# Moving the cast and the copy of the products from VectorE to ScalarE in the coefficients' stage

### What is the reference?

```python
count = jax.ops.segment_sum(ones, seg, num_segments=2 * R * n).reshape(2 * R, n, 1)   # R = 9
cnt = jnp.maximum(count, 1.0)
for r in range(R):
    for inv in (0, 1):
        s = r + R * inv
        msum = agg[s] @ W[s] + count[s] * b[s]
        hidden = 2.0 * (hidden + msum) / cnt[s]
...
deg = jax.ops.segment_sum(jnp.ones_like(dst, dtype=x.dtype), dst, num_segments=n)
```

### What was edited?

VectorE's one block of products is parted in two. `scan(i)` ends with the scan, `pieces(i)` has the rest and now stands after `select(i-1)`. ScalarE casts the upper piece and copies the whole products (18 columns); in its program this `cast(i-1)` stands between the second and the third copy of turn(i). The second mask product becomes a `max` on the 18 columns that the mask kept; the others are zeroed once.

```diff
-                V.tensor_scalar(mask[:, 1, :].rearrange("p (b k) -> p b k", k=KK),
-                                iota[:, 0:KK].unsqueeze(1).to_broadcast([P, GB, KK]), 0.0, None, ALU.is_equal)
+                V.memset(sc0[:, 1, :], 0.0)
...
-                def products(i):
+                def scan(i):
                     v.wait_ge(counted, i + 1)
                     cnt = ps_c[:, i % 2, 0:GB * KK]
...
-                    V.scalar_tensor_tensor(sc0[:, 0, :], cnt, 1.0, mask[:, 0, :], ALU.max, ALU.mult)
-                    ins = V.scalar_tensor_tensor(sc0[:, 1, :], cnt, 1.0, mask[:, 1, :], ALU.max, ALU.mult)
+                    firsts = lambda a: a.rearrange("p (b k) -> p b k", k=KK)[:, :, 0]
+                    V.tensor_scalar(firsts(sc0[:, 1, :]), firsts(cnt), 1.0, None, ALU.max)
+                    ins = V.scalar_tensor_tensor(sc0[:, 0, :], cnt, 1.0, mask[:, :], ALU.max, ALU.mult)
                     link(ins)
                     v.sem_inc(c_free, 1)
-                    link(V.tensor_tensor_scan(pr[:, :], sc0[:, 0, :], sc0[:, 1, :], 0.0, ALU.mult, ALU.add))
-                    if i >= 2:
-                        v.wait_ge(look_ps, 2 * (i - 1))
-                    V.tensor_copy(pself[:, blocks], pr[:, :].rearrange("p (b k) -> p b k", k=KK)[:, :, KK - 1])
-                    link(V.tensor_copy(pcs[:, i % 2, 0, :], pr[:, :]))
+                    if i >= 1:
+                        v.wait_ge(whole_sb, i)
+                    V.tensor_tensor_scan(pr[:, :], sc0[:, 0, :], sc0[:, 1, :], 0.0, ALU.mult, ALU.add).then_inc(scanned, 1)
+
+                def pieces(i):
+                    v.wait_ge(cast_sb, i + 1)
                     link(V.tensor_tensor(rest[:, :], pr[:, :], pcs[:, i % 2, 0, :], ALU.subtract))
                     link(V.tensor_copy(pcs[:, i % 2, 1, :], rest[:, :]))
                     V.tensor_tensor(pcs[:, i % 2, 2, :], rest[:, :], pcs[:, i % 2, 1, :], ALU.subtract).then_inc(pcs_ready, 1)
...
                 for i in range(NG_ + 2):
                     if i < NG_:
                         build(i)
                     if 1 <= i <= NG_:
-                        products(i - 1)
+                        scan(i - 1)
                     if i >= 2:
-                        ins = select(i - 2)
-                link(ins)
+                        select(i - 2)
+                    if 1 <= i <= NG_:
+                        pieces(i - 1)
...
+                def cast(i):
+                    act.wait_ge(scanned, i + 1)
+                    if i >= 2:
+                        act.wait_ge(look_ps, 2 * (i - 1))
+                    C.activation(pcs[:, i % 2, 0, :], pr[:, :], ACT.Copy).then_inc(cast_sb, 1)
+                    C.activation(pself[:, i * GB:(i + 1) * GB], pr[:, :].rearrange("p (b k) -> p b k", k=KK)[:, :, KK - 1], ACT.Copy) \
+                        .then_inc(whole_sb, 1)
+
                 for i in range(NG_):
                     for q, (o, w) in enumerate(TURNS):
                         act.wait_ge(turned, i * 4 + q + 1)
                         if q == 0 and i >= 2:
                             act.wait_ge(look_ps, 2 * (i - 1))
                         C.activation(hot_t[:, i % 2, o * P:(o + w) * P], ps_t[:, q % 2, 0:w * P], ACT.Copy).then_inc(t_sb, 1)
+                        if q == 1 and i >= 1:
+                            cast(i - 1)
+                cast(NG_ - 1)
```

More of the change, by code:

```diff
@@ L1992, in build_scales @@
         w4 = t("w4", [P, NSP, PER], BF16)
-        mask = t("mask", [P, 2, GB * KK])
+        mask = t("mask", [P, GB * KK])
         hot_p = t("hot_p", [P, 2, P, GT], BF16)
@@ L2027, in build_scales @@
         hot_ready, hot_used = sem("hot_ready"), sem("hot_used")
+        picked, scanned, cast_sb, whole_sb = sem("picked"), sem("scanned"), sem("cast_sb"), sem("whole_sb")
         counted, c_free, turned, t_sb = sem("counted"), sem("c_free"), sem("turned"), sem("t_sb")
@@ L2137, in _ @@
                 V.tensor_copy(f(identb), f(ident))
-                V.tensor_scalar(mask[:, 1, :].rearrange("p (b k) -> p b k", k=KK),
-                                iota[:, 0:KK].unsqueeze(1).to_broadcast([P, GB, KK]), 0.0, None, ALU.is_equal)
-                V.tensor_scalar(mask[:, 0, :].rearrange("p (b k) -> p b k", k=KK),
+                V.memset(sc0[:, 1, :], 0.0)
+                V.tensor_scalar(mask[:, :].rearrange("p (b k) -> p b k", k=KK),
                                 iota[:, 0:KK].unsqueeze(1).to_broadcast([P, GB, KK]), 0.0, None, ALU.is_gt)
@@ L2219, in select @@
                     V.tensor_reduce(psel4[:, strips, :].rearrange("p s c -> p (s c)"), prod4[:, i % 2, :, :], AX.X, ALU.add)
-                    return V.tensor_reduce(psel[:, strips], prod[:, i % 2, :, :], AX.X, ALU.add)
+                    V.tensor_reduce(psel[:, strips], prod[:, i % 2, :, :], AX.X, ALU.add).then_inc(picked, 1)
                 for i in range(NG_ + 2):
@@ L2225, in _ @@
                     if 1 <= i <= NG_:
-                        products(i - 1)
+                        scan(i - 1)
                     if i >= 2:
-                        ins = select(i - 2)
-                link(ins)
+                        select(i - 2)
+                    if 1 <= i <= NG_:
+                        pieces(i - 1)
+                v.wait_ge(picked, NG_)
+                v.wait_ge(whole_sb, NG_)
                 V.tensor_scalar(deg[:, :], deg[:, :], 1.0, None, ALU.add).then_inc(deg_ready, 1)
```

### What does the profiler show before the change?

The page is one execution under the profiler, slowest core; times in us unless marked ns, Lnnn a source line. Parts: engine busy times, 40 slices in busy tenths (PEclk is TensorE's granted clock), DMA queues, the critical chain, the costliest instruction groups (busy, mean ns, idle before and its releaser), DMA issues. The chain is left out here.

```text
span 3444.9 us, 90805 instructions
## 1 busy us (share of the span) xinstructions
PE 2975.5 (86%) x27040; PEld 1853.9 (54%) x27068; DVE 2577.1 (75%) x7869; ACT 1780.2 (52%) x5112; POOL 2051.0 (60%) x2081
## 2 busy tenths in 40 slices
PE   5684849839999999997899999999799998898887
PEld 4573638825555555554455555555455555455554
DVE  4647979957777777875788888888755554788887
ACT  3240014414444444443677777777633333688777
POOL 0077720047666766663776667667377776666664
PEclk9999965569999999998999999999899999899999
DMA  0000030036666656665455555555466665677776
GB/s 16 1 3 2 2 103 2 3 86 177 171 169 169 172 167 167 174 175 138 122 149 148 144 146 147 144 146 145 111 163 177 176 177 155 183 203 203 196 201 170
DMA packets 342363, 456.79 MB, mean 133 GB/s; under 512 B 83868, under 2 KB 311893, under 8 KB 341717
## 3 DMA queue, kind: packets, MB, share of 16 engines
q1 hardware_dynamic: 276405, 333.18, 31.0%
q0 software_dynamic: 65824, 121.94, 16.8%
HBM read 317.78 MB, written 136.92 MB: 132 GB/s over the span
## 5 line engine op out<-in xcount | busy, mean ns | idle before, releaser
L2836 PE MATMUL r_ps_h<-r_sel,r_y 128*128 128x384 bf16 x2620 | 737.8, 332 | 36.5 <-DVE r_y L2617 32.0
L2726 ACT ACTIVATE r_y<-r_yt,n_rw 128x128 f32<-128x128 f32 (+1 forms) x1310 | 440.1, 392 | 527.6 <-DVE r_yt L2596 207.4
L2549 POOL DMA_INDIRECT r_xg<-in_x,n_idx x524 | 519.9, 992 | 240.1 <-issue 235.5
L2549 POOL DMA_INDIRECT r_xg<-dram_h,n_idx x524 | 506.7, 967 | 219.7 <-issue 212.1
L2836 PEld LDWEIGHTS r_ps_h<-r_sel,r_y 128*128 128x128 bf16 x2620 | 257.8, 98 | 379.4 <-DVE r_y L2617 187.7
L3006 POOL DMA_INDIRECT k_xg<-dram_hs,n_gi x328 | 316.2, 964 | 195.8 <-PE k_ps_h L3213 92.7
L2836 PE MATMUL r_ps_h<-r_sel,r_yr 128*128 128x384 bf16 x1310 | 432.1, 330 | 0.0
L3006 POOL DMA_INDIRECT k_xg<-dram_x,n_gi x328 | 320.8, 978 | 140.1 <-issue 94.9
L2609 DVE TENSOR_SCALAR r_sel<-n_iota,n_rw 128x384 bf16<-128x384 f16 x1310 | 387.8, 345 | 0.0
L1555 POOL DMA_INDIRECT dram_slots<-b_recs,b_rowi x196 | 215.0, 1097 | 225.5 <-DVEq L1679 163.4
L2615 DVE TENSOR_TENSOR r_yr<-r_y 128x384 f32<-128x384 f32 (+1 forms) x524 | 253.3, 483 | 98.2 <-ACT r_y L2726 78.6
(11 more groups left out here) (382 smaller groups left out, 6438.8 us busy)
## 6 DMA issues: line engine op xcount, KB each, us to landing
r_xin<-in_xt SPq DMA_DIRECT2D x131, 192.0 KB, 2.5
r_cb<-dram_crow SPq DMA_DIRECT2D x131, 192.0 KB
dram_h1t<-r_hc SPq DMA_DIRECT2D x131, 192.0 KB, 2.5
dram_h<-r_outb SPq DMA_DIRECT2D x131, 192.0 KB
r_xin<-dram_h1t SPq DMA_DIRECT2D x131, 192.0 KB, 2.5
dram_x<-r_outb SPq DMA_DIRECT2D x131, 192.0 KB
k_xin<-dram_x SPq DMA_DIRECT2D x131, 192.0 KB
dram_hs<-k_outb SPq DMA_DIRECT2D x131, 192.0 KB
```

The source lines that it names most:

```text
L2549: G.indirect_dma_start(to_, None, gathered[0:sh.N, :], bass.IndirectOffsetOnAxis(ap=at, axis=0)) \
L2726: ins = C.activation(y[0:n, q, c, :], yt[0:n, q % 2, c, :], ACT.Copy, scale=at_of(rw, j)[0:n, TILES + c:TILES + c + 1])
L2836: ins = M.matmul(acc, piece, sel[:, h, c, :], start=False, stop=c == last_tile and k == 2)
```

### What were the times without the change?

| what | value |
| --- | --- |
| median of 3 runs | 3441.41 us (3434.63 to 3442.63) |
| the profiled execution | 3446.62 us, span 3444.9 us |
| first build of the stage starts, on VectorE | 494.70 us |
| in 500 to 680 us, share busy | VectorE and TensorE above 90% |
| from 560 to 660 us, mean of one on VectorE: deg (L2196) | 320 ns |
| the same: mask products (L2197, L2198), each | 486 and 485 ns |
| the same: scan (L2201) | 833 ns |
| the same: 18-column copy (L2204), cast of the upper piece (L2205) | 176 and 321 ns |
| the same: rest (L2206), middle piece (L2207), lower piece (L2208) | 496, 329, 496 ns |
| the same: picking (L2213, L2216, L2219, L2220) | 451, 491, 453, 480 ns |
| ScalarE's copies (L2278): 1024 columns and 768 columns | 1024 and 805 ns |
| look-ups of a pass (L2321, L2327): 602.68 to 605.58, and 611.41 to 613.84 | 2.90 and 2.43 us |
| granted TensorE clock in 602.50 to 609.30, and in 611.30 to 613.80 | 0.50 and 1.00 |

### Faster or slower?

The kernel now needs 0.80% more time.

The changed kernel takes 3465.3 us (median of 5, 3458.0 to 3468.24) against 3434.63 us for the kernel before in the same runs (median of 5, 3421.4 to 3442.63). The ratio over the runs is 1.0080, 95% interval 1.0059 to 1.0101 (the two medians alone would give 1.0089): about 0.8% slower.

What follows compares the result with a forecast made beforehand. It took a closed loop through VectorE, TensorE and ScalarE as the bound: terms written as 9.4 us, 9.6 with look-ups, against 8.5, so +23 us over some 21 passes. Forecast 3465 us, 8 times in 10 between 3448 and 3480.

Steps and rivals of the forecast that it cites:

- VectorE does not set the pace alone: In this stage VectorE and TensorE are both nearly full; 0.8 us a pass, 18 us over 22, comes only if VectorE alone paces.
- a ring closes: VectorE's pieces(i-1) wait for ScalarE's cast(i-1), behind two copies of turn(i), so behind count(i) and build(i); build(i+1) follows those pieces.
- the ring makes a pass about 9.6 us: Terms of the closed loop written as 9.4 us, 9.6 with the look-ups' delay, against 8.5: +1.1 us a pass.
- build to count: VectorE's build of 2.93 us, with TensorE's count started about 0.1 us later.
- count: TensorE's count in each pass, put at 1.75 us.
- first copy: From TensorE's first transpose to ScalarE's first copy of the turn, put at 1.08 us.
- two copies: ScalarE's two copies of the turn ahead of the cast, put at 1.94 us.
- cast and handovers: ScalarE's cast, estimated at 0.43 us from the 1024- and 768-column copies, plus 0.2 us for two handovers.
- pieces and links: VectorE's three pieces, 0.50 + 0.33 + 0.50 us, and about 0.1 us of links.
- the look-ups beside the build may push the count 0.1 to 0.3 us later: TensorE's look(i-1), up to 2.90 us, runs beside VectorE's build and may delay the count by 0.1 to 0.3 us.
- some 21 passes of 1.1 us are lost, the start costs some and the shorter tail gives 1 back: Whole stage: +23 us over some 21 passes; shorter tail returns 1; lost overlap at the start costs an unstated amount.
- the time would not grow if the count and the transposes ran at the clock of 1.00: TensorE at 1.00 instead of 0.50: about 1.4 us less, pass 8.2 us, about 3436 us; no chance of its own given.

### Why the kernel became slower, and how the prediction fared

The main cause is a ring through three engines. ScalarE's cast of pass i-1 stands in its program behind two copies of pass i's transposes; those need VectorE's build of pass i and TensorE's count; and VectorE, which needs the cast for its pieces, may not build pass i+1 before they are done. A pass went from about 8.5 to 9.53 us, with VectorE idle for 1.97 us of it. With the cast alone moved ahead of those copies, the kernel came back to a ratio of 1.0027 (0.9997 to 1.0057) to the kernel before and a pass to 8.51 us; with the cast one copy later a pass took 10.80 us and the kernel 1.56% more than before; with the cast back on VectorE, a pass took 8.5 us and the ratio was 1.0023 (0.9996 to 1.0051). The clock is not the cause: in 510 to 660 us the mean granted TensorE clock was 0.60 in the kernel before, 0.58 in the changed one, and 0.58 also with the cast moved ahead of the copies, where the time came back.

The Trainium skill's page "PSUM — Partial Sum Buffer", section "Engine vs sequencer instructions", says that the queues of ScalarE and VectorE are strictly first in, first out. The trace agrees: in the pass that began at 605.86 us the scan was done at 610.48, ScalarE was idle until 611.75, and the cast still came at 613.57, after the two copies ahead of it.

Point by point:

- That VectorE does not set the pace alone, so that the 0.8 us a pass taken off it does not come out as time: this held. With the cast moved ahead of ScalarE's copies, VectorE waited 0.85 us a pass for look-ups instead of 0.1, and the kernel was not faster than before. In the changed kernel VectorE's listed waits in the stage grew from 5.5 to 49.5 us, by 44.0, and the stage by 24.7; the other 19.3 us, 0.88 a pass, is the work taken off VectorE. Nearly all of the waiting is for the cast (494 to 713 us: total us, times, longest us):

```profile
DVE d_rest L2208 <- ACT d_pcs L2283: 46.2, 21, 6.7
```

The Trainium skill's "Perfetto Trace Analysis", section "Optimizing Scalar/DVE Operations", says that if VectorE is saturated, handing work to ScalarE may make sense. VectorE was busy for 154.1 of 162 us here (504 to 666 us of the kernel before) and the handing over gained nothing, even where the cast did not stand behind the copies, since the look-ups on TensorE came no sooner.

- That a ring closes, through ScalarE's copies and back to VectorE's next build: this held. Where only the cast's place in ScalarE's program differed, VectorE's wait for it in the middle of the stage followed: none, 1.97 and 3.23 us a pass with no, two and three copies of the transposes ahead of it.
- That the ring makes a pass about 9.6 us: measured 9.53, but the hit is luck. The forecast wrote 9.4 us as the sum of its terms; they add up to 9.86, and with its 0.1 to 0.3 for the look-ups to about 10.1, which by its own steps gives an estimate of some 3475 us for the kernel. The terms were together 0.33 too long, and the slip in the sum took 0.46 off. Term by term, measured against forecast: build to count 2.98 against 2.93 + 0.1; count 1.83 against 1.75; first copy 1.08 in both; two copies 1.82 against 1.94, as the cast starts 0.12 us before the copy ahead of it ends; cast and handovers 0.51 against 0.43 + 0.2; pieces and links 1.31 against 1.43.
- That the look-ups beside the build may push the count 0.1 to 0.3 us later: that step failed. In the pass that began at 605.86 us the count started 0.06 us after VectorE's last build instruction (608.78 to 608.84), and in each of the 20 passes from the third build on the gap was 0.05 to 0.07 us, whether the look-ups were the slower or the faster ones. It was close: in that pass the look-ups ended 0.01 us ahead of the build.
- That some 21 passes of 1.1 us are lost, the start costs some and the shorter tail gives 1 back: the sizes were off and cancelled. The 19 passes between the third build and the last took 9.54 us against 8.54, 19.1 us in all. The second pass alone took 12.65 us against 6.73, 5.9 more, which the sum did not price: VectorE waited 6.7 us for the first cast, which stood behind all four copies of the first pass and two of the second. The tail from the last build gave 0.3 back, not 1. The second pass in VectorE's timeline:

```profile
497.79 2.15 DVE L2184 TENSOR_TENSOR d_hot_p<-d_iotar,d_pp 128x3840 bf16<-128x3840 bf16 x1
...
509.13 0.50 DVE L2208 TENSOR_TENSOR d_rest<-d_pr,d_pcs 128x324 f32<-128x324 f32 x1 [6.72 <-ACT d_pcs L2283]
...
510.44 2.15 DVE L2184 TENSOR_TENSOR d_hot_p<-d_iotar,d_pp 128x3840 bf16<-128x3840 bf16 x1
```

- That the kernel takes 3465 us: measured 3465.3, and being this close is luck as well. The forecast added 24 us to 3441.41 us for the kernel before; in the runs compared the kernel before took 3434.63, and the medians differ by 30.7.
- That the time would not grow if the count and the transposes ran at the clock of 1.00: it did not happen. In the pass that began at 605.86 us the granted clock was 0.50 in the count and in the transposes that the cast waits for, as before. The 1.4 us that would then have left the ring suppose that both take half the time; no run shows this, and the look-ups took 2.90 us at 0.50 and 2.43 at 1.00, far from half. The changed kernel by stretches (length, then busy us of PE, PEld, DVE, ACT and POOL, then the granted clock): look-ups, count, first transposes, later transposes.

```profile
605.90:608.80 2.90, 2.73 (x90) 2.62 (x90) 2.90 (x5) 0.35 (x1) 0.00 (x0) 0.86 0.00 0
608.84:610.65 1.81, 1.81 (x30) 1.81 (x31) 1.66 (x5) 0.00 (x0) 0.00 (x0) 0.50 0.03 9
610.67:612.80 2.13, 1.90 (x19) 1.64 (x17) 1.41 (x4) 1.05 (x2) 0.00 (x0) 0.50 0.00 0
612.83:615.50 2.67, 1.77 (x14) 1.42 (x14) 1.35 (x4) 2.67 (x5) 0.00 (x0) 0.63 0.00 0
```

### What carries over to other kernels?

Before an instruction goes to a less busy engine, ask what stands ahead of it in that engine's program: it inherits the waits of all of that. If one of them waits for the next pass of the engine that needs the result, the passes no longer overlap, and the length of that ring, summed from the rows, is the new time of a pass where it is longer than the old one. Price the first passes by themselves: there the passes do not overlap yet, and here one of them cost 5.9 us. And where two engines are both nearly full, look for who waits for whom: taking work off the one that waits only lengthens its waits.

### What was not expected of the hardware?

TensorE set the pace of this stage at little more than half its clock: in 504 to 666 us of the kernel before it was busy for 151.2 of 162 us, and the mean granted clock was 0.61. From 564 us on its passes alternate between two lengths, and the clock with them: a pass at 0.50 took 8.64 us, the next, at a mean of 0.70, took 8.38.

```profile
564.21:572.85 8.64, 8.07 (x152) 7.50 (x151) 8.17 (x18) 3.67 (x4) 0.00 (x0) 0.50 0.01 2
572.85:581.23 8.38, 7.81 (x156) 7.29 (x154) 8.06 (x17) 3.66 (x4) 0.00 (x0) 0.70 0.01 2
```

In the kernel before, a count (605.40 us on) and the first transposes behind it ran at the lower level (0.50, 1.2 GHz). The rise to the upper one (1.00, 2.4 GHz) came late in the transposes (0.59 in 609.30 to 611.30) and held for the look-ups of 611.30 to 613.80, which took 2.43 us; the look-ups one pass earlier stayed at 0.50 and took 2.90. Nearly all of the gain is in the 18 matmuls of 54 columns; the 72 of 12 columns took almost as long at twice the clock:

```profile
602.68 2.07 PE L2321 MATMUL d_ps_q<-d_pcs,d_hot_t 128*128 128x12 bf16 x72 [0.30 <-PE d_ps_t L2307]
...
604.61 0.97 PE L2327 MATMUL d_ps_q<-d_pcs,d_hot_t 128*128 128x54 bf16 x18
...
611.41 1.97 PE L2321 MATMUL d_ps_q<-d_pcs,d_hot_t 128*128 128x12 bf16 x72 [0.30 <-PE d_ps_t L2307]
...
613.23 0.61 PE L2327 MATMUL d_ps_q<-d_pcs,d_hot_t 128*128 128x54 bf16 x18
```

Why one pass got the upper level and the other not was not tried.
